# The last two units of the second LayerNorm worked pair by pair, with the order lists of four engines laid anew

## The diff under test

Units 6 and 7 of the second LayerNorm are worked as four single pairs, 12 to 15. Each pair has the first half of a PSUM bank (0 to 3) to itself instead of half of a bank shared with its neighbour, and each step has a form for one pair with a semaphore of its own. The two runs of idle matmuls (`keep_busy`) near the end of TensorE's list write to banks 7 and 6 instead of 0. Besides, the lists of TensorE, ScalarE, GpSimd and VectorE are put in another order from the first group on; the diff below shows their last parts. In them the last group's gate steps on TensorE stand behind the turns of unit 5 and among the turns back of units 2 and 3, and VectorE takes the last gate behind the variance of unit 5. The number and size of all other steps stay as they were.

```diff
+SINGLE = PAIRS - 2 * HP
...
+        def single_bank(i):
+
+
+            return bank(i - SINGLE)[:, 0:TOK]
+
+        def single(a, i):
+
+
+            return a[:, 1, i // HP, (i % HP) * 4:(i % HP + 1) * 4]
...
+            def turn_pair(i):
+
+                pe.wait_ge(s_px1, i - SINGLE + 1)
+                pe.wait_ge(s_tl, 2 if i < SINGLE + 2 else 4)
+                for h in range(2):
+                    mm = nc.tensor.matmul(single_bank(i)[:, h * HALF:(h + 1) * HALF], xs[:, i, h * HALF:(h + 1) * HALF],
+                                          const("centre"), start=True, stop=True)
+                mm.then_inc(s_pturn, 1)
+
+            def turn_back_pair(i):
+
+                pe.wait_ge(s_pnorm, i - SINGLE + 1)
+                for h in range(2):
+                    mm = nc.tensor.transpose(single_bank(i)[:, h * HALF:(h + 1) * HALF], tm[:, i, h, :], const("ident"))
+                mm.then_inc(s_pback, 1)
...
-                    (product, 3, 6), (gate_logit, 2), (turn_back, 0), (first_vector, 3), (turn_back_part, 2, 1),
-                    (turn_back, 1), (second_vector, 3), (turn, 1, 4), (gate_hidden, 3), (turn, 1, 5),
-                    (gate_logit, 3), (turn_back, 2), (turn_back, 3), (turn_back_part, 3, 1), (turn, 1, 6),
-                    (turn, 1, 7), (turn_back, 4), (turn_back, 5), (keep_busy, 7), (turn_back, 6), (turn_back, 7),
-                    (keep_busy, 5),
...
+                    (second_vector, 2), (product, 3, 5), (turn, 1, 2), (gate_hidden, 2), (turn, 1, 3),
+                    (gate_logit, 2), (product, 3, 6), (turn_back, 0), (turn_back_part, 2, 1), (turn_back, 1),
+                    (first_vector, 3), (turn, 1, 4), (second_vector, 3), (turn, 1, 5), (turn_back, 2),
+                    (gate_hidden, 3), (turn_back, 3), (gate_logit, 3), (turn_back_part, 3, 1), (turn_pair, 12),
+                    (turn_pair, 13), (turn_back, 4), (turn_pair, 14), (turn_pair, 15), (turn_back, 5),
+                    (keep_busy, 7, 7), (turn_back_pair, 12), (turn_back_pair, 13), (turn_back_pair, 14),
+                    (turn_back_pair, 15), (keep_busy, 5, 6),
...
+            def square_pair(i):
+
+                act.wait_ge(s_pturn, i - SINGLE + 1)
+                act.wait_ge(s_var[1], i // HP + 1 - SQ_SLOTS)
+                at = (i % HP) * 4
+                nc.scalar.activation(sq[1][:, (i // HP) % SQ_SLOTS, at:at + 4, 0:C],
+                                     single_bank(i).rearrange("t (a c) -> t a c", c=C), ACT.Square,
+                                     scale=float(C) ** -0.5).then_inc(s_psq, 1)
+
+            def copy_sum_pair(i):
+
+                act.wait_ge(s_pback, i - SINGLE + 1)
+                a = nc.scalar.activation(tl_cm[:, i, :], single_bank(i), ACT.Copy, accum_out=tl_sum[:, i:i + 1])
+                if i % HP == HP - 1:
+                    a.then_inc(s_tl, 1)
...
-                    (square, 1, 6), (split_high, 3), (square, 1, 7), (copy_sum, 4), (split_high, 4), (copy_sum, 5),
-                    (split_high, 5), (copy_sum, 6), (copy_sum, 7),
...
+                    (copy_sum, 3), (split_high, 2), (split_high, 3), (square_pair, 12), (square_pair, 13),
+                    (copy_sum, 4), (square_pair, 14), (square_pair, 15), (split_high, 4), (copy_sum, 5),
+                    (copy_sum_pair, 12), (split_high, 5), (copy_sum_pair, 13), (copy_sum_pair, 14),
+                    (copy_sum_pair, 15),
...
+            def inverse_root_pair(i):
+
+                pool.wait_ge(s_pvar, i - SINGLE + 1)
+                nc.gpsimd.tensor_tensor(single(rstd, i), single(var, i), minus_half[:, 0:4], ALU.pow).then_inc(s_prstd, 1)
...
-                    (inverse_root, 1, 6), (inverse_root, 1, 7),
+                    (inverse_root_pair, 12), (inverse_root_pair, 13), (inverse_root_pair, 14),
+                    (inverse_root_pair, 15),
...
+            def add_gated_pair(i):
+
+                j = i // HP
+                dve.wait_ge(s_gate, j // 2 + 1)
+                dve.wait_ge(s_back[j % 2], j // 2 + 1)
+                nc.vector.scalar_tensor_tensor(xs[:, i, :], place(1, j)[:, (i % HP) * TOK:(i % HP + 1) * TOK],
+                                               gate_s[:, 1, i:i + 1], xs[:, i, :], ALU.mult, ALU.add).then_inc(s_px1, 1)
+
+            def variance_pair(i):
+
+                dve.wait_ge(s_psq, i - SINGLE + 1)
+                at = (i % HP) * 4
+                nc.vector.tensor_reduce(single(var, i), sq[1][:, (i // HP) % SQ_SLOTS, at:at + 4, :], AX, ALU.add)\
+                    .then_inc(s_pvar, 1)
+
+            def normalise_pair(i):
+
+                dve.wait_ge(s_prstd, i - SINGLE + 1)
+                nc.vector.tensor_tensor(tm[:, i, :, :].rearrange("t h (b c) -> t (h b) c", c=C),
+                                        single_bank(i).rearrange("t (a c) -> t a c", c=C),
+                                        per_c(single(rstd, i)), ALU.mult).then_inc(s_pnorm, 1)
...
-                    (normalise, 1, 3), (variance, 1, 4), (split_low, 0), (gate, 3), (add_gated, 6), (variance, 1, 5),
-                    (add_gated, 7), (normalise, 1, 4), (variance, 1, 6), (normalise, 1, 5), (variance, 1, 7),
-                    (split_low, 1), (normalise, 1, 6), (split_low, 2), (normalise, 1, 7),
...
+                    (split_low, 0), (gate_relu, 3), (variance, 1, 5), (split_low, 1), (gate, 3),
+                    (add_gated_pair, 12), (add_gated_pair, 13), (normalise, 1, 4), (add_gated_pair, 14),
+                    (variance_pair, 12), (add_gated_pair, 15), (variance_pair, 13), (normalise, 1, 5),
+                    (variance_pair, 14), (normalise_pair, 12), (variance_pair, 15), (normalise_pair, 13),
+                    (split_low, 2), (normalise_pair, 14), (normalise_pair, 15),
```

More of the change, by code:

```diff
@@ L241, in build @@
         s_norm = [sem(f"normalised{n}") for n in range(2)]
+        s_px1 = sem("x1_of_pair_done")
+        s_pturn = sem("pair_turned_to_tokens")
+        s_psq = sem("pair_squared")
+        s_pvar = sem("variance_of_pair_done")
+        s_prstd = sem("rstd_of_pair_done")
+        s_pnorm = sem("pair_normalised")
+        s_pback = sem("pair_turned_back")
         s_half = sem("token_halves_added")
@@ L511, in _ @@
                     (token_mean, 0), (turn, 0, 7), (covariance, 0), (turn_back_part, 0, 0), (token_mean, 1),
[L512 to L520, removed]
@@ L521, in _ @@
-                    (gate_hidden, 1), (product, 3, 4), (gate_logit, 1), (first_vector, 2), (turn_back_part, 1, 1),
-                    (product, 3, 5), (second_vector, 2), (turn, 1, 2), (gate_hidden, 2), (turn, 1, 3),
-                    (product, 3, 6), (gate_logit, 2), (turn_back, 0), (first_vector, 3), (turn_back_part, 2, 1),
-                    (turn_back, 1), (second_vector, 3), (turn, 1, 4), (gate_hidden, 3), (turn, 1, 5),
-                    (gate_logit, 3), (turn_back, 2), (turn_back, 3), (turn_back_part, 3, 1), (turn, 1, 6),
@@ L526, in _ @@
-                    (turn, 1, 7), (turn_back, 4), (turn_back, 5), (keep_busy, 7), (turn_back, 6), (turn_back, 7),
-                    (keep_busy, 5),
+                    (trace, 0), (turn_back_part, 1, 0), (covariance, 1), (turn_back_part, 2, 0), (token_mean, 2),
+                    (product, 0, 0), (trace, 1), (covariance, 2), (product, 0, 1), (token_mean, 3), (trace, 2),
+                    (turn_back_part, 3, 0), (product, 0, 2), (covariance, 3), (product, 1, 0), (product, 0, 3),
+                    (product, 2, 0), (product, 1, 1), (trace, 3), (product, 0, 4), (product, 2, 1), (product, 1, 2),
@@ new lines, in _ @@
+                    (product, 0, 5), (product, 1, 3), (turn_w1,), (product, 2, 2), (product, 0, 6), (product, 1, 4),
+                    (product, 3, 0), (first_vector, 0), (product, 1, 5), (second_vector, 0), (product, 2, 3),
+                    (gate_hidden, 0), (product, 3, 1), (product, 1, 6), (gate_logit, 0), (spread_w1,),
+                    (product, 2, 4), (first_vector, 1), (product, 3, 2), (product, 2, 5), (second_vector, 1),
+                    (turn, 1, 0), (turn_back_part, 0, 1), (product, 2, 6), (product, 3, 3), (gate_hidden, 1),
@@ new lines, in _ @@
+                    (turn, 1, 1), (gate_logit, 1), (first_vector, 2), (product, 3, 4), (turn_back_part, 1, 1),
+                    (second_vector, 2), (product, 3, 5), (turn, 1, 2), (gate_hidden, 2), (turn, 1, 3),
+                    (gate_logit, 2), (product, 3, 6), (turn_back, 0), (turn_back_part, 2, 1), (turn_back, 1),
+                    (first_vector, 3), (turn, 1, 4), (second_vector, 3), (turn, 1, 5), (turn_back, 2),
+                    (gate_hidden, 3), (turn_back, 3), (gate_logit, 3), (turn_back_part, 3, 1), (turn_pair, 12),
@@ L710, in _ @@
                     (square, 0, 6), (copy_mean, 0), (square, 0, 7), (copy_mean, 1), (scale_cov, 0), (copy_mean, 2),
[L711 to L719, removed]
@@ L720, in _ @@
-                    (gate_tanh, 2), (copy_sum, 0), (split_high, 0), (copy_sum, 1), (split_high, 1), (square, 1, 4),
```

(44 more changed lines are left out.)

## The computation

```python
# layer norm over channels, covariance pooling, gate from the matrix square root
y = _ln_c(x)                                   # first LN, eps 1e-6
cov = covpool(y); r = sqrtm_newton_schulz(cov, 5)
s = mean(r, axis=1)
gate = sigmoid(w2 @ relu(w1 @ s + b1) + b2)    # one number per image and channel
x1 = x + gate * y
# feed-forward on tokens
t = _to_tokens(x1)
u = _ln_t(t)                                   # second LN, eps 1e-5
logits = mean(u, axis=1) @ Wr + br             # needs all tokens of an image, softmax needs all images
w = softmax(min(capacity / loads, 1) * softmax(logits)); top_w, top_i = top_k(w, 2)
h = gelu(u @ W1[e] + b1[e]); v = h @ W2[e] + b2[e]    # the two experts of each image
out = layer_norm(v_mixed + u) * gamma + beta   # third LN
result = x1 + out
```

## Where the time went without the edit

| what | before |
|---|---|
| median of 3 runs (lowest to highest) | 121.23 us (121.02 to 121.61) |
| the profiled execution's own time | 121.63 us |
| its span in the trace | 119.6 us |
| PE busy | 109.2 us, 91% |
| DVE busy | 80.0 us, 67% |
| ACT busy | 79.9 us, 67% |
| POOL busy | 68.4 us, 57% |
| all `inverse_root` steps (L787), 16 of 128x8 | 27.1 us, mean 1716 ns |
| start of the first instruction of routing (L1026) | 68.91 us |

### Profiler output for the unedited kernel

The page is one execution under the profiler, slowest core; times in us unless marked ns, Lnnn a source line. Parts: engine busy times, 40 slices in busy tenths (PEclk is TensorE's granted clock), DMA queues, the critical chain, the costliest instruction groups (busy, mean ns, idle before and its releaser), DMA issues.

```text
span 119.6 us, 3700 instructions
## 1 busy us (share of the span) xinstructions
PE 109.2 (91%) x1389; PEld 88.5 (74%) x1389; DVE 80.0 (67%) x193; ACT 79.9 (67%) x210; POOL 68.4 (57%) x104
## 2 busy tenths in 40 slices
PE   6999899999999999999989698899999999999541
PEld 6899587979898898888968676566767677676330
DVE  1049999995445746978999355493766565676881
ACT  4055515657864458458998767999999898895300
POOL 2049999703300069837298200998788968763650
PEclk9999999999999999999999999999999999999985
DMA  2999400000000000000031440023545502202024
GB/s 53 310 327 285 106 5 0 5 0 8 0 5 8 0 5 0 5 0 0 0 69 25 88 88 0 3 50 66 109 95 109 172 30 88 84 9 88 0 88 175
DMA packets 9728, 7.65 MB, mean 64 GB/s; under 512 B 880, under 2 KB 9456, under 8 KB 9712
## 3 DMA queue, kind: packets, MB, share of 16 engines
q1 hardware_dynamic: 9712, 7.43, 22.8%
HBM read 3.23 MB, written 2.10 MB: 45 GB/s over the span
## 4 chain that ended last, share of the span: by engine, by line
PE 62%; DVE 11%; POOL 10%; issue 7%; ACT 4%; DMA 2%; SPq 0%; POOLq 0%; DVEq 0%; ACTq 0%
PE ps L456 11%; PE ps L543 10%; PE ps L589 8%; PE ps L381 7%; POOL rstd L787 6%; PE ps L398 4%; PE ps L419 4%; POOL zr_s L835 3%; PE ps L390 3%; PE ps L465 3%; DMA xs<-in_x 2%; PE ps L611 2%; DVE var L859 2%; DVE tm L864 2%; PE ps L502 2%
## 5 line engine op out<-in xcount | busy, mean ns | idle before, releaser
L787 POOL TENSOR_TENSOR rstd<-var,minus_half 128x8 f32<-128x8 f32 x16 | 27.1, 1716 | 12.8 <-DVE var L859 12.8
L748 ACT ACTIVATE h_s<-ps,b_sel,back_sel 128x256 f32<-128x256 f32 x64 | 30.7, 593 | 2.0 <-PE ps L543 1.9
L824 POOL TENSOR_TENSOR w_s<-w_all,w_sel 128x64 f32<-128x64 f32 x64 | 19.0, 334 | 8.0 <-DVE onehot_w L1075 8.0
L381 PE MATMUL ps<-consts,xs 128*128 128x128 f32 x128 | 18.1, 294 | 0.7 <-DVE xs L965 0.5
L835 POOL TENSOR_TENSOR zr_s<-zv_s,minus_half 128x8 f32<-128x8 f32 (+1 forms) x9 | 13.6, 1516 | 8.5 <-DVE zv_s L1094 8.2
L381 PEld LDWEIGHTS ps<-consts,xs 128*128 128x128 f32 x128 | 16.3, 203 | 2.2 <-issue 0.9
L456 PE MATMUL ps<-V,T 64*64 64x65 f32 (+1 forms) x448 | 17.1, 221 | 0.1
L543 PE MATMUL ps<-tl_split,w_split 128*128 128x256 f16 x128 | 16.9, 275 | 0.1
L650 ACT ACTIVATE sq<-ps 128x512 f32<-128x512 f32 x16 | 9.6, 597 | 10.1 <-PE ps L381 9.9
L589 PE MATMUL ps<-h_s,w_s 128*64 128x256 f32 x128 | 15.8, 386 | 0.3 <-DVE b_mix L1078 0.3
L543 PEld LDWEIGHTS ps<-tl_split,w_split 128*128 x128 | 11.7, 97 | 5.6 <-issue 3.0
(11 more groups left out here) (126 smaller groups left out, 176.2 us busy)
## 6 DMA issues: line engine op xcount, KB each, us to landing
xs<-in_x SPq DMA_DIRECT2D x8, 256.0 KB, 5.2
tl_split<-tl_half SPq DMA_DIRECT2D x32, 64.0 KB, 2.1
out_y<-xs SPq DMA_DIRECT2D x7, 256.0 KB, 2.2
w_all<-in_w SPq DMA_DIRECT2D x3, 256.0 KB, 6.8
out_y<-xs SPq DMA_DIRECT2D x2, 128.0 KB, 1.8
smalls<-in_smalls SPq DMA_DIRECT2D x1, 178.0 KB, 5.8
consts<-in_consts SPq DMA_DIRECT2D x1, 97.5 KB, 3.6
consts<-in_consts SPq DMA_DIRECT2D x1, 64.0 KB, 1.9
```

The costliest lines, as they stand in the source:

```text
L381: mm = nc.tensor.matmul(place(n, j)[:, at:at + 128], xs[:, j * HP + p, h * HALF:(h + 1) * HALF], const("centre"), start=True, stop=True)
L748: a = nc.scalar.activation(h_s[:, i % SLOTS, b, k, :], ps_h[i % 2][:, at:at + TOK], ACT.Gelu, scale=back_sel[:, 2 * i + b, k:k + 1], bias= ...
L787: nc.gpsimd.tensor_tensor(rstd[:, n, j, :], var[:, n, j, :], minus_half[:, 0:4 * HP], ALU.pow)\
L824: a = nc.gpsimd.tensor_tensor(w2_s[:, i % SLOTS, b, k, :], w2_all[:, bass.ds(e, 1), :].rearrange("f e c -> f (e c)"), w_sel[:, 2 * i + b, ...
```

## Timing with the edit

The kernel now needs 0.94% less time.

The changed kernel took 120.12 us in the median of 20 runs (119.82 to 121.76), the kernel before 121.52 us in 20 runs (120.46 to 122.5). The ratio is 0.9906, 95% interval 0.9881 to 0.9931: 0.9% faster, some 1.1 us; the medians lie 1.40 us apart. The ratio is taken over fast runs alone, and the 121.76 was a slow one. The profiled execution of after took 119.99 us with a span of 117.8 us.

The account below looks back on a forecast made before the run. TensorE was taken to set the pace up to 60 us, then GpSimd's pows before routing. Saving 0.9 us behind the last pow less 0.32 gave a gain of 0.6 us; likeliest 120.7 us, range 119.7 to 121.7.

Parts of the forecast that it names:

- the sum itself: At routing: 0.9 us saved behind the last pow, less 0.32 for GpSimd ending later, a gain of 0.6 us.
- The place: End of the second LayerNorm: GpSimd's last pows and the steps behind them hold routing; everything behind routing shifts equally.
- the reordered lists would do little before 60 us: Up to 60 us: TensorE, busy all 10.00 us from 50 to 60, is only reordered; little expected, some scatter.
- The gap ahead of the pairs' pows would close: On GpSimd behind unit 5's pow, ending at 62.84 us: first pair's variance is ready, so the 0.33 us gap closes.
- The price of the smaller pow: On GpSimd, units 6 and 7: four pair pows take 4.04 us against 3.39 for two units, losing 0.65.
- The tail behind the last pow: Last pow to routing: normalise 0.40, turn back 0.35, copy 0.55, hops 0.1; 1.4 us instead of 2.32, saving 0.9.
- The idle matmuls ahead of the first pair's turn back: On TensorE: may hold the first pair's turn back, but later pairs wait for the pow anyway; no cost counted.
- The stated risk: a later last gate: Gate behind two more turns back and unit 5's variance: pairs' variances up to 1.3 us late, time 121.9 us.

## Looking back

### Why the prediction was right, and where its steps missed

All times here are counted from the first token mean (the first matmul whose start can be compared between traces, at 12.60 us before and 12.04 after), unless the two traces' own clock is named.

**The main cause.** GpSimd's pows for the last two units of the second LayerNorm, 6 and 7, can start only when two things are there: GpSimd must be through with units 4 and 5, and the variance of unit 6 (or of its first pair) must be done. Before, both came almost together: GpSimd was free at 50.24 us and the variance was there at 50.50. The new orders with the units left whole freed GpSimd 1.89 us sooner, but the variance came only 0.08 sooner, and GpSimd idled 2.15 us; that kernel ran at 0.9972 of before (0.9935 to 1.0008). The old orders with the units split in pairs moved neither by more than 0.22 us; that kernel ran at 1.0024 (0.9991 to 1.0058). With both, GpSimd is free 1.90 us sooner and the first pair's variance is there 1.35 sooner, so the first pow behind unit 5 starts 1.34 us sooner and routing 1.19, and the kernel ran at 0.9906, and at 0.9888 when it was run again. The parts sum to 0.3 us in the traces, and to 0.6 at most if the order of ScalarE's steps in the kernel with pairs alone cost all of the 0.33 us that GpSimd still waited there. The other 0.6 to 0.9 us comes from having both.

**Direction and size.** 120.7 us was forecast (the sum itself gives 121.2 less 0.6, or 120.6) and 120.12 measured, within the range and on the side that was named likeliest. The gain of 0.6 us was half of what the traces show at routing (1.19). That it came so near was partly luck. The forecast added up the pairs with the orders worth nothing, and the kernel that is just that gained 0.06 us at routing. In the whole change two misses went against each other: the pows started 1.34 us sooner where 0.33 had been allowed, and the tail behind them gave 0.49 where 0.9 had been counted on.

**The place.** That the start of routing hangs on GpSimd's last pows and the tail behind them held. That everything behind routing is only shifted held too, as far as can be read: 1.19 us at routing became 1.24 at the end of the span, and two traces of the new kernel differ by 0.25 us there.

**The step that failed: the reordered lists would do little before 60 us.** The argument was that up to 60 us TensorE sets the pace, is busy all the time, and its work is only reordered. TensorE was busy, but the chain of waits of the kernel before leaves it at 57.48 us of its own trace and runs through VectorE alone up to the pow at 63.17. And a list decides which result comes first. In the new kernel the centring of unit 4 starts 1.57 us sooner (at 54.04 us of its trace instead of 56.17), with the same matmuls in all. Unit 5's pow ended 1.9 us sooner by that. Putting the last group's gate steps back where they were gave unit 4's pow back 0.93 of the 1.79 us by which it had moved; the other 0.86 us stems from earlier parts of the lists, which no run took apart.

**The gap ahead of the pairs' pows would close.** It opened, from 0.33 to 0.90 us, because GpSimd was done with unit 5 so much sooner. In the kernel with pairs alone, which is the case that the sum described, it stayed at 0.33 us: the first pair's variance ended 0.25 us behind the pow of unit 5. There ScalarE worked two `split_high` steps (casts of finished tokens to 16 bit, 1.17 us together) ahead of the pair's square, one more than before.

**The price of the smaller pow: right.** 4.04 us was forecast for four, 4.03 measured, against 3.39 for two of double width. But it isn't a loss in the new kernel. With one pow for each of the two units instead, the last pow ended at the same time within 0.04 us, as the wider pow has to wait for two pairs, and routing's first matmul came 0.18 us later.

**The tail behind the last pow: mis-sized.** For normalise, turn back and summed copy of the last pair 1.4 us was forecast and 1.86 measured, against 2.35 before, so 0.49 us was won instead of 0.9. Normalise and turn back took 0.44 us each where 0.40 and 0.35 had been set down, and the last copy stood 0.40 us behind ScalarE's queue. With a `split_high` moved ahead of that queue routing started 0.36 us sooner, 1.49 behind the last pow. That brought nothing that shows in the time (0.9916 of before): ten records of idle matmuls on TensorE then held routing's first matmul, which stood 0.51 us behind the first instruction of routing instead of 0.25 and so came only 0.10 us sooner.

**The idle matmuls ahead of the first pair's turn back.** The forecast saw that they may hold it and counted nothing for that, as later pairs wait for the pow anyway. They held that turn back for 1.45 us: the pair was normalised at 63.17 us of the trace and turned back from 64.62. Its copy came late by that, with ScalarE idle for 0.94 us, and the last pair's copy then stood in the queue of the copies before it. So they are a likely part of the longer tail; no run took them away, and it stays open how much.

**The stated risk: a later last gate.** It was feared that the gate, behind two more turns back and a variance at 0.66 us each, would make the pairs' variances up to 1.3 us late. Three such steps are 2.0 us; 1.3 covers two. The gate came at 46.75 us, before at 46.84: the earlier parts of the lists had won back just what its new place costs. With the gate put back it came 0.77 us sooner, and yet routing started 0.43 us later than in the new kernel, and the median lay 0.60 us above it on the same chip (0.9942 of before, 0.9910 to 0.9974, against 0.9888, 0.9841 to 0.9935). So the later place is part of the gain.

**With the terms as measured.** Against before: the first pow behind unit 5 starts 1.34 us sooner, the pows cost 0.64 more, and the tail is 0.49 shorter: 1.19 us. With pairs alone: 0.21 sooner, 0.62 more, 0.47 shorter: 0.06 us. With orders alone: 0.07 sooner, 0.16 less, no shorter tail: 0.23 us.

### What to carry to other kernels

Where a step waits for two things, the engine being free and its input, find out which ends last, and by how much the other is ahead. Here the input came last, 0.26 us behind the engine, and freeing the engine 1.9 us sooner by itself started the step 0.07 us sooner. An earlier input by itself could not have won more than the 0.33 us for which the engine was idle; no run moved it alone. With both moved the step started 1.34 us sooner. A small margin in the profile is a warning that a half-change may measure as nothing.

Splitting an instruction isn't free: four pows of half the width took 4.03 us, two of full width 3.23 to 3.39. Here it paid where another engine waited for the first piece. The Trainium skill, page "Perfetto Trace Analysis", section "Optimizing Scalar/DVE Operations", says of ScalarE and VectorE that where they aren't saturated "but are causing bubbles on other engines, breaking up instructions may allow work to be completed sooner". The traces agree: with the new orders and whole units GpSimd waited 2.15 us for VectorE, which was busy for 1.65 of them, and the split brought that wait to 0.90; with the old orders the wait was 0.33 us, and the split left it at that.

The list of an engine that is busy all the time can still be put in a better order. And filler work on it, such as matmuls that keep it busy, is sized for one timing of its neighbours. It has to be looked at again when they get faster: here it came to hold routing's first matmul once the step ahead of that came 0.36 us sooner.

### What the runs showed of the hardware

GpSimd's pow on 128x4 took 1.01 us and on 128x8 about 1.62 (3.24 us for two), so half the width costs 62%. The same instruction of 128x8 took 3.64 to 3.83 us for two where it ran for units 4 and 5; what slowed it there wasn't looked into.

The first loads and what hangs on them scatter by as much as this change is worth. The first token mean started between 11.91 and 12.96 us in the eight profiled executions, with all lists alike up to there. In two of them the chain of waits goes through a load of x: it landed at 6.81 us with the mean at 12.04, and at 7.73 with the mean at 12.96, 5.23 us behind it both times. Between two executions of the new kernel the start differed by 0.15 us only, so how far one kernel scatters by itself is hardly measured. Behind the mark these two agreed within 0.01 us at routing and within 0.25 at the end of the span. In comparing two traces up to routing, such a mark is worth more than the spans.
